# State-space loop: the scan's input in two PSUM banks instead of SBUF, feed and scan in turn

## The diff under test

The scan's input `inp` moves from SBUF (one buffer for each channel half) to PSUM banks 6 and 7, one buffer for both halves. A feed therefore waits for the scan before it, and the order becomes feed, scan, feed, scan. The last weighting reads C from PSUM and not from its SBUF copy. `o_ps` moves from bank 6 to bank 0, and `mag` and `pos`, which lay in the room of `inp`, become tiles of their own.

```diff
-        inp = sb(f"{name}_inp", [P, H, 2, T])
+        mag, pos = (sb(f"{name}_{k}", [P, BATCH, H, SEQ]) for k in ("mag", "pos"))
...
-        mag, pos = room(inp[:, 0], BATCH, H, SEQ), room(inp[:, 1], BATCH, H, SEQ)
...
-        b_ps, c_ps, y_ps, o_ps, rank_ps = banks[:, 0:2, :], banks[:, 2:4, :], banks[:, 4:6, :], banks[:, 6, :], banks[:, 7, :]
+        b_ps, c_ps, y_ps, o_ps, rank_ps = banks[:, 0:2, :], banks[:, 2:4, :], banks[:, 4:6, :], banks[:, 0, :], banks[:, 7, :]
+        inp = banks[:, 6:8, :]
...
             def feed(c, h):
                 dve.wait_ge(b_made.sem, b_made.at(c))
-                if c:
-                    dve.wait_ge(scanned.sem, scanned.at((c - 1, h)))
-                nc.vector.tensor_tensor(inp[:, h], b_ps[:], du[:, h:h + 1, :].to_broadcast([P, 2, T]), ALU.mult)\
+                if h:
+                    dve.wait_ge(scanned.sem, scanned.at((c, 0)))
+                elif c:
+                    dve.wait_ge(scanned.sem, scanned.at((c - 1, H - 1)))
+                nc.vector.tensor_tensor(inp[:], b_ps[:], du[:, h:h + 1, :].to_broadcast([P, 2, T]), ALU.mult)\
                     .then_inc(fed.sem, fed.step((c, h)))
...
                 nc.vector.tensor_tensor_scan(hs[:, c % 2, h].rearrange("p s t -> p (s t)"), dA[:, c % 2, h].rearrange("p s t -> p (s t)"),
-                                             inp[:, h].rearrange("p s t -> p (s t)"), 0.0, ALU.mult, ALU.add)\
+                                             inp.rearrange("p s t -> p (s t)"), 0.0, ALU.mult, ALU.add)\
                     .then_inc(scanned.sem, scanned.step((c, h)))
...
+            dve.wait_ge(positive.sem, positive.at((1, H - 1)))
             for c in CS:
-                if c == 0:
-                    for h in HS:
-                        feed(0, h)
-                        scan(0, h)
-                else:
-                    for h in HS:
-                        feed(c, h)
-                    for h in HS:
-                        scan(c, h)
+                for h in HS:
+                    feed(c, h)
+                    scan(c, h)
...
             last = hs[:, c % 2, h]
-            nc.vector.tensor_tensor(last, last, cb[:, c % 2], ALU.mult).then_inc(last_weighed.sem, last_weighed.step("step"))
+            nc.vector.tensor_tensor(last, last, c_ps[:], ALU.mult).then_inc(last_weighed.sem, last_weighed.step("step"))
```

## The program it belongs to

```python
delta = softplus(dt @ dtw + dtb)
A = -exp(A_log)
def step(h, inp):
    d_t, b_t, c_t, u_t = inp
    dA = exp(d_t[..., None] * A)
    h = dA * h + (d_t * u_t)[..., None] * b_t[:, None, :]
    y = einsum('bdn,bn->bd', h, c_t)
    return (h, y)
_, ys = scan(step, h0, xs)
y = (ys + u * Dp) * silu(z)
return y @ ow
```

## The kernel as it stood

| | |
|---|---|
| measured, median of 3 | 943.89 us |
| profiled execution, slowest core (span) | 939.9 us |
| VectorE busy | 710.4 us (76%) |
| PE busy | 587.1 us (62%) |
| GpSimd busy | 380.0 us (40%) |
| ScalarE busy | 379.1 us (40%) |
| scans (L661), 72 | 224.2 us, mean 3148 ns |
| feeds (L652), 72 | 84.1 us, mean 1202 ns |
| GpSimd's weightings (L727), 67 | 212.9 us; shortest 2333 ns, median 2356, longest 4203 |
| VectorE's last weighting (L682), 5 | 15.9 us, mean 3181 ns |

### Profiler output for the unedited kernel

How to read it: one execution, slowest core, us unless ns; L and a number is a source line. 1 busy time by engine, 2 the same in 40 slices (tenths; PEclk the granted TensorE clock), 3 DMA queues, 4 the chain that set the end, 5 groups by cost and what they waited for, 6 DMA issues and landing times. The chain is left out here.

```text
span 939.9 us, 7908 instructions; the slowest of 8 cores (930.7 to 939.9 us)
## 1 busy us (share of the span) xinstructions
PE 587.1 (62%) x2269; PEld 323.0 (34%) x2269; DVE 710.4 (76%) x972; ACT 379.1 (40%) x820; POOL 380.0 (40%) x211
## 2 busy tenths in 40 slices
PE   4000001799847679975767576756576567988977
PEld 2000000546634237742324232422242223465455
DVE  4998995245467956669997999699959994853953
ACT  3300000445418324284407541753166423854863
POOL 0335200124303610037763676367725871940940
PEclk8555555788967779977778777878977778999999
DMA  3980000000000000000000000000000000000000
GB/s 86 275 252 0 0 3 1 0 1 1 2 12 0 1 0 1 0 12 0 0 1 12 0 1 0 12 0 1 0 11 1 0 0 1 1 1 1 1 1 12
DMA packets 14159, 16.53 MB, mean 18 GB/s; under 512 B 7370, under 2 KB 10404, under 8 KB 13604
## 3 DMA queue, kind: packets, MB, share of 16 engines
q1 hardware_dynamic: 13108, 15.86, 6.1%
q10 hardware_dynamic: 1008, 0.17, 0.1%
HBM read 15.68 MB, written 0.26 MB: 17 GB/s over the span
## 5 line engine op out<-in xcount | busy, mean ns | idle before, releaser
L727 POOL TENSOR_TENSOR m_hs<-m_hs,m_cb 128x1024 f32<-128x1024 f32 x67 | 212.9, 3192 | 104.2 <-DVE m_hs L661 104.2
L661 DVE TENSOR_TENSOR_SCAN m_hs<-m_dA,m_inp 128x1024 f32<-128x1024 f32 x72 | 224.2, 3148 | 0.3
L444 PE MATMUL m_bank<-m_hs,w_c_ident 128*128 128x512 f32 x268 | 163.3, 764 | 35.2 <-POOL m_hs L727 35.2
L547 ACT ACTIVATE m_dA<-m_delta,m_decay 128x510 f32<-128x510 f32 x144 | 94.2, 711 | 38.0 <-DVE m_hs L661 33.1
L444 PEld LDWEIGHTS m_bank<-m_hs,w_c_ident 128*128 128x128 f32 x268 | 66.6, 252 | 120.5 <-issue 68.0
L2118 PE MATMUL p_tps<-w_c_ident,p_h 128*32 128x128 f32 x4 | 1.0, 415 | 144.0 <-DVE p_h L2188 144.0
L428 PE MATMUL m_bank<-m_bc,sel 96*128 96x512 bf16 x72 | 28.9, 494 | 95.7 <-DVE m_inp L652 81.6
L652 DVE TENSOR_TENSOR m_inp<-m_bank,m_du 128x1024 f32<-128x1024 f32 x72 | 84.1, 1202 | 0.2
L555 ACT ACTIVATE m_cb<-m_bank 128x1024 f32<-128x1024 f32 x36 | 36.8, 1021 | 89.9 <-POOL m_hs L727 66.8
L2112 ACT ACTIVATE p_ht<-p_tps 32x512 f32<-32x512 f32 x1 | 0.6, 587 | 130.2 <-PE p_tps L2118 130.2
L2118 PEld LDWEIGHTS p_tps<-w_c_ident,p_h 128*32 128x32 f32 x4 | 0.4, 129 | 145.2 <-DVE p_h L2188 145.1
(11 more groups left out here) (387 smaller groups left out, 1430.5 us busy)
## 6 DMA issues: line engine op xcount, KB each, us to landing
w_m_in_w<-in_m_in_w SPq DMA_DIRECT2D x5, 256.0 KB
m_hs<-in_m_tap_rows SPq DMA_DIRECT2D x5, 256.0 KB, 2.7
w_c_pos<-in_c_pos SPq DMA_DIRECT2D x1, 1024.0 KB
w_moe_gate<-in_moe_gate SPq DMA_DIRECT2D x1, 1024.0 KB
w_moe_up<-in_moe_up SPq DMA_DIRECT2D x1, 1024.0 KB
w_moe_down<-in_moe_down SPq DMA_DIRECT2D x1, 1024.0 KB
w_l_qkw<-in_l_qkw SPq DMA_DIRECT2D x2, 512.0 KB, 6.5
w_l_rw<-in_l_rw SPq DMA_DIRECT2D x2, 512.0 KB, 6.9
```

What stands on the lines that cost most here:

```text
L444: mm = nc.tensor.matmul(y_ps[:, h, :], C.ident[:], hs[:, c % 2, h, s, :], start=False, stop=c == CS[-1 - h] and s == 1)
L547: a = nc.scalar.activation(by_sequence(dA[:, c % 2, h, s, :])[:, :, 1:], by_sequence(delta[:, h, :])[:, :, 1:], ACT.Exp, scale=decay[:, h, ...
L661: nc.vector.tensor_tensor_scan(hs[:, c % 2, h].rearrange("p s t -> p (s t)"), dA[:, c % 2, h].rearrange("p s t -> p (s t)"), inp[:, h].rea ...
L727: nc.gpsimd.tensor_tensor(hs[:, c % 2, h], hs[:, c % 2, h], cb[:, c % 2], ALU.mult)\
```

## Timing with the edit

Change in run time: -3.7%.

The changed kernel takes 907.88 us (median of 4 runs, 904.9 to 912.25); the kernel before takes 943.9 us (4 runs). The ratio is 0.9632, with a 95% interval of 0.9597 to 0.9667. That is 36 us less, clearly faster, but 21 us short of the forecast 887 us and just outside its range of 873 to 904 us. The profiled execution has a span of 903.0 us, 36.9 us less than before. Medians here are over all executions of a kernel, while the ratios leave out the slow ones, in which one die ran at a lower granted clock and took longer.

What follows compares the result with a forecast made beforehand. VectorE was taken to bound the state-space loop: 59 us from scans and 10 us from last weightings gave a floor near 875 us; PE's lateness gave back 13 us, so likeliest 887 us, range 873 to 904.

Steps and rivals of the forecast that it cites:

- The main cause of the gain: VectorE's scans: with one PSUM operand they stop taking turns with GpSimd's weighting, each about 2.29 us, saving 59 us over 72.
- The step that failed: State-space loop: VectorE is the path, so savings up to 69 us show; feed plus scan takes 2.29 + 1.20 = 3.5 us.
- PE's lateness: PE's B, C and sums fit at the high clock, miss by some 1.6 us at the low one; 13 us given back.
- The last weighting's 10 us: VectorE's own last weighting in each of five layers falls from 3.18 us to a feed's 1.20 us: 10 us.
- The strongest way to the other side: Scan still takes turns with GpSimd despite PSUM; a pair grows about 0.7 us, time near 955 us; chance of slower 0.07.

## Looking back

### Why the prediction was right in its direction and too low by 21 us

The words used here: VectorE's *feed* multiplies B by delta times u, its *scan* runs the recurrence on the result, and GpSimd's *weighting* multiplies the states by C. A half step is one feed and one scan. The *loop* of a layer runs from the product of delta and u to VectorE's last weighting, the *tail* from there to the layer's last addition.

- **The main cause of the gain was forecast and is shown.** The prediction said that VectorE's scan and GpSimd's weighting take turns at SBUF, and that a scan with one operand in PSUM would not. That is why the kernel is 36 us faster: the sum of the scans fell by 59.6 us (forecast 59 us), and every scan takes 2.29 us. With the new order alone and the input still in SBUF the kernel took 966.2 us, 22 us more than before, and a half step took 4.64 us, as long as the 2.35 us of the weighting plus the 2.29 us of the scan. With the scan's operands in SBUF but the weighting cut to 0.25 us, the scans took 2.28 us. So neither the order nor SBUF alone explains it: it is two engines that exclude each other. The Trainium skill, page "SBUF — State Buffer", section "Who interferes with whom", says that a VectorE instruction with two SBUF inputs contends with a GpSimd instruction that reads SBUF, and one with at most one SBUF input (outside the two-port modes) does not; these traces agree, 2.29 us against up to 4.45 us for the scan.
- **The step that failed: that the whole saving in the scans would show, at a half step of 2.29 + 1.20 = 3.5 us.** The half step lasts 3.66 us, where the same two operations in a packed order take 3.31 us. The prediction took the durations of operations that ran packed and put them in an order in which every feed waits for the scan just before it, and every scan for the feed just before it, as the two channel halves share one input. Call the time that this costs the handoff; it had no term in the sum. With C copied to SBUF only for the first c, so that two more banks were free, one shared input took 7.32 us per pair of half steps and two inputs took 6.62 us, both in PSUM. In the packed order the next operation starts about 0.1 us before the profile's end of the last one, in the chained order up to 0.1 us after it. It is the wait and not the alternation: with the new order but an input in SBUF for each half, a feed starts 0.08 us before the scan in front of it ends. Over the five layers, between loops that no longer wait for PE, the handoff comes to 22.7 us: 5.1 us in each of the four 16-state loops (60.1 against 55.0 us) and 2.3 us in the 8-state one. Against the 59.6 us of the scans it counts as 19.3 us (the next point), and it accounts for the miss: 887 + 19 = 906 us, and 907.9 us was measured.
- **The balance on the slowest cores.** Scans save 59.6 us; the five loops together went from 312.1 us to 285.9 us, a gain of only 26.2 us. Of the difference, 14.1 us are PE's late sums, shown by putting PE's sums ahead of its copies (loops of 271.8 us), and the remaining 19.3 us are put down to the handoff. They are less than 22.7 us because the 59.6 us already hold a part of it: they count 164.6 us for scans that stand apart, while with two inputs in PSUM the packed scans were busy for 160.9 us. The tails add 41.6 - 30.4 = 11.2 us. Together 37.4 us, against 36.9 us between the two profiled spans.
- **PE's lateness was right as a mechanism, and its sum came out near partly by luck.** The forecast had PE fit at the high clock, miss by some 1.6 us at the low one, and give back 13 us in all, from 26 steps at a third of that each. Four waits of 1.83 us and nine shorter ones add up to 14.5 us: half of the 26 steps wait, for 1.1 us as a mean. From the start of PE's B copies to the end of VectorE's feed, the granted clock was 0.50 to 0.68 in the 13 steps with a wait and 1.00 in the 13 without. The four longest come where it was 0.50 throughout, after PE had stood idle for 5.4 to 5.5 us.
- **The last weighting's 10 us arrived, but reading C from PSUM did not bring them.** With C read from SBUF again the changed kernel took 908.4 us, and the operation still took 1.22 us. It had taken 3.18 us before because GpSimd's own weighting, itself delayed to 4.17 us, was still running. That edit of the change is worth nothing.
- **The strongest way to the other side was sound as a mechanism.** The prediction gave 955 us for scans that still take turns under the new order; the kernel with exactly that took 966.2 us. The PSUM operand is what kept the change off that path.

### What to carry to other kernels

If two engines stretch each other's operations, compare the shortest with the mean in each group: the surplus is the collision, and moving one operand to PSUM can take it away without touching the other engine. Then look at what the move does to the order: an operation that waits for its neighbour on the same engine pays a handoff each time (0.35 us per half step here), so a shared buffer that turns a packed order into a chain can give back a third of the gain. Price a new order from rows that have the same waits, not from the durations of packed operations. A second input buffer, where there is room for one, avoids the chain: with two inputs in PSUM, in a kernel that leaves out the later copies of C, the time was 868.4 us against 900.9 us with one.

### What the runs showed of the hardware

- Scan and weighting exclude each other for the whole instruction. With the new order and the input in SBUF a half step took 4.64 us, as long as 2.35 + 2.29 us, and a weighting of 0.25 us stretched to 2.09 us behind a scan. A feed with one SBUF and one PSUM operand kept 1.2 us under the weighting.
- Where each operation waits for the one just before it, VectorE takes 0.35 us more per feed and scan; operands in PSUM cost at most 0.03 us per feed. The Trainium skill, page "VectorE: DVE Perf Modes", section "The DRAIN you can't avoid", reports eight copies that took the same time with a semaphore after each as with one only after the last. Here every feed and every scan signals a semaphore in both kernels, and what differs is whether the wait is for the operation just before; pairs of 7.32 and 6.62 us show that such a wait has a price, and the measurement decides. The same section says that a next operation that is not held starts earlier than when the pipeline has emptied; the packed scans here, 4.45 us for two that take 2.26 to 2.29 us each, agree with an early start.
- The profile's releaser can be the wrong engine: 7.3 us of waits were put down to ScalarE's dA, and vanished when only PE's order was changed. ScalarE's burst of dA for a later step ended at 314.31 us, at nearly the same moment as PE's sums (314.2 us), and the scan started at 314.36 us.
